# GNN and mixture-of-experts kernel: two elementwise jobs from GpSimd to VectorE, z one item sooner, routing on logits

**Profile.** How to read it: one execution, slowest core, us unless ns; L and a number is a source line. 1 busy time by engine, 2 the same in 40 slices (tenths; PEclk the granted TensorE clock), 3 DMA queues, 4 the chain that set the end, 5 groups by cost and what they waited for, 6 DMA issues and landing times.

```text
span 592.3 us, 9369 instructions
## 1 busy us (share of the span) xinstructions
PE 556.8 (94%) x3023; PEld 481.0 (81%) x3023; DVE 441.0 (74%) x1130; ACT 311.2 (53%) x533; POOL 101.2 (17%) x67
## 2 busy tenths in 40 slices
PE   3999999899999999999999999999999999999697
PEld 3777987887799778987799778987799778997585
DVE  6689666779675994679675994679676993679785
ACT  5322332458535772458535772458435772158674
POOL 2330231320113101320113101320113101110100
PEclk9999999999999989999999989999999989999989
DMA  6100010162104500161103500162104400160141
GB/s 189 36 1 1 0 37 2 36 217 71 35 2 142 177 18 18 35 219 67 35 2 142 177 18 18 35 217 69 36 2 142 142 18 18 40 220 28 39 177 37
DMA packets 25759, 43.15 MB, mean 73 GB/s; under 512 B 1462, under 2 KB 20236, under 8 KB 23820
## 3 DMA queue, kind: packets, MB, share of 16 engines
q1 hardware_dynamic: 25740, 42.91, 22.2%
HBM read 38.45 MB, written 4.46 MB: 72 GB/s over the span
## 4 chain that ended last, share of the span: by engine, by line
PE 62%; DVE 26%; issue 6%; ACT 4%; DMA 1%; DVEq 0%; SPq 0%
PE bank L942 19%; PE bank L944 18%; PE bank L943 18%; DVE scs L552 12%; DVE work L819 7%; PE bank L1068 2%; ACT scs L383 2%; PE bank L961 1%; DVE scr L579 1%; DVE Q L878 1%; ACT work L487 1%; DVE zT_next L552 1%; DVE zT L552 1%; DMA work<-in_adj_dram 1%; PE bank L1075 1%
## 5 line engine op out<-in xcount | busy, mean ns | idle before, releaser
L487 ACT ACTIVATE work<-bank,cols 128x512 f32<-128x512 f32 x128 | 87.0, 680 | 26.2 <-PE bank L944 25.9
L383 ACT ACTIVATE scs<-work 128x512 fp32r<-128x512 f32 (+1 forms) x129 | 82.8, 642 | 25.1 <-DVE work L819 24.3
L552 DVE TENSOR_TENSOR scs<-work,scs 128x512 fp32r<-128x512 f32 x128 | 87.5, 683 | 1.4
L552 DVE TENSOR_TENSOR GT<-bank,GT 128x512 fp32r<-128x512 f32 x48 | 32.3, 688 | 47.5 <-ACT GT L383 47.5
L942 PE MATMUL bank<-M,GT 128*128 128x384 f32 x192 | 65.8, 343 | 0.1
L944 PE MATMUL bank<-M,GT 128*128 128x384 f32 x192 | 65.1, 339 | 0.0
L943 PE MATMUL bank<-M,GT 128*128 128x384 f32 x192 | 65.0, 339 | 0.0
L383 ACT ACTIVATE GT<-bank 128x512 fp32r<-128x512 f32 x48 | 27.7, 594 | 69.7 <-PE bank L944 65.4
L819 DVE TENSOR_TENSOR work<-work,GT 128x512 f32<-128x512 f32 x90 | 61.1, 684 | 2.6 <-ACT work L487 2.1
L333 POOL TENSOR_TENSOR rstd<-ve,nhalf 128x8 f32<-128x8 f32 x16 | 29.6, 1848 | 186.0 <-DVE ve L570 186.0
L878 DVE TENSOR_TENSOR Q<-bank,bias 128x384 f32<-128x384 f32 x64 | 35.5, 556 | 30.6 <-PE bank L944 29.5
(11 more groups left out here) (189 smaller groups left out, 1338.6 us busy)
## 6 DMA issues: line engine op xcount, KB each, us to landing
GT<-comb_rows SPq DMA_DIRECT2D x8, 1536.0 KB, 7.1
Q<-comb_rows SPq DMA_DIRECT2D x16, 512.0 KB, 5.8
GT<-comb_rows SPq DMA_DIRECT2D x7, 1024.0 KB, 6.6
xn<-in_x_dram SPq DMA_DIRECT2D x16, 256.0 KB, 7.7
out_dram<-outs SPq DMA_DIRECT2D x16, 256.0 KB, 2.3
GT<-comb_rows SPq DMA_DIRECT2D x7, 512.0 KB, 4.3
work<-in_adj_dram SPq DMA_DIRECT2D x4, 256.0 KB, 4.7
Q<-in_L_ffn_w_dram SPq DMA_DIRECT2D x2, 512.0 KB, 5.3
```

What stands on the lines that cost most here:

```text
L383: return nc.scalar.activation(dst, src, ACT.Copy)
L487: nc.scalar.activation(hid[:, i % 2, :], bank[UP_BANK[i % 3]][:, :], ACT.Gelu, bias=cols[:, B1_COL + e:B1_COL + e + 1]).then_inc(gelu_done, 1)
L552: return v.tensor_tensor(dst, src, hi.bitcast(FP32), ALU.subtract)
```

**Starting point.**

| what | before |
|---|---|
| median of 3 runs | 593.79 us (593.36 to 595.9) |
| the profiled execution, its span | 594.08 us, 592.3 us |
| mean granted TensorE clock | 0.988 of full |
| TensorE (PE) busy | 556.8 us, 94% |
| VectorE (DVE) busy | 441.0 us, 74% |
| ScalarE (ACT) busy | 311.2 us, 53% |
| GpSimd (POOL) busy | 101.2 us, 17% |

**Computes.**

```python
x = x + gnn(layernorm(x), adj, ...)          # x: 16 x 512 x 128
x = x + moe(layernorm(x), router_w, w1, b1, w2, b2)

def gnn(x0):                                 # 8 Euler steps, dt = 1/8
    h = x0 @ fc_in_w.T + fc_in_b
    for _ in range(8):
        h = h + dt * (alph * 0.5 * (adj @ h - h) + h @ w_eff - h + x0)
    return h

def moe(tokens):                             # 8 experts, the best 2 per token
    probs = softmax(tokens @ router_w.T)
    rw, re = top_k(probs, 2)
    rw = rw / maximum(rw.sum(-1), 1e-12)
    combine = zeros(N, E).at[arange(N)[:, None], re].set(rw)
    out = tokens
    for e in range(8):
        y = gelu(tokens @ w1[e] + b1[e]) @ w2[e] + b2[e]
        out = out + combine[:, e:e + 1] * y
    return out
```

**Modification.**

- GpSimd no longer makes `Q[:, 0] + xg` and the low parts of x0. VectorE makes the first low part of x0 ahead of the last Q tile, the second behind the low part of y2, and the sum behind the low parts of y1. ScalarE makes the high parts of x0 right behind x0. GpSimd keeps the inverse roots and the residual sum.
- The scaling of z begins at item 4 and its transposes stand at item 10 (before: 5 and 11). ScalarE copies the first sample's sum one item sooner.
- Routing takes the two largest logits; the weights of the two come from one tanh of half their difference in place of exp, sum, division and renormalisation: 15 counted steps in place of 23.

```diff
-        RT_OWN = 23
+        RT_OWN = 15
-        Z_SCALE, Z_ITEM = 5, 11
+        Z_SCALE, Z_ITEM = 4, 10
...
@@ gpsimd, iteration
                 if not final:
                     inverse_root(0, g + 1)
-                pool.wait_ge(xg_copied, g + 1)
-                pool.wait_ge(q_ready, T * g + T)
-                nc.gpsimd.tensor_tensor(Q[:, 0], Q[:, 0], xg[:, :, :, :], ALU.add).then_inc(xq_ready, 1)
-                if not final:
-                    low_x0(g + 1)
+                inverse_root(1, g)
...
@@ scalar
-                nc.scalar.activation(rt[:, 1], rt[:, 0], ACT.Exp).then_inc(rt_exp, 1)
+                nc.scalar.activation(rm[:, 4, :], rm[:, 3, :], ACT.Tanh, scale=0.5).then_inc(rt_tanh, 1)
...
-                    if i == ITEMS - 3:
+                    if i == ITEMS - 4:
                         copy_sum(h, 0)
...
                 item_high(h, ITEMS - 1)
-                if g is not None:
-                    route_exp(g)
                 if more:
                     high_x0t(g + 1)
+                elif g is not None:
+                    route_tanh(g)
                 copy_sum(h, 1)
...
                     if p == 0 and not final:
                         scale_x0(g + 1)
-                if not final:
-                    high_x0(g + 1)
+                        high_x0(g + 1)
...
                     if not final:
-                        for k in range(3):
+                        high_gt(g + 1, 0, 0)
+                        route_tanh(g)
+                        for k in range(1, 3):
                             high_gt(g + 1, k, k)
...
@@ vector
+            def low_x0(g, b):
+                dve.wait_ge(x0_hi, GB * g + b + 1)
+                low(x0s[:, 1, :, b], x0[:, :, b], x0s[:, 0, :, b]).then_inc(x0_lo, 1)
...
@@ route_on, parts 0 to 3
+                    routed(h, 4, v.scalar_tensor_tensor(out=rt[:, 5], in0=rt[:, 0], scalar=0.0, in1=rank[:, :, :],
+                                                        op0=ALU.is_equal, op1=ALU.mult))
+                    routed(h, 5, v.tensor_reduce(rm[:, 1, :], rt[:, 5], AX.X, ALU.max))
+                    routed(h, 6, v.tensor_tensor(rt[:, 3], rt[:, 5], per_token(1), ALU.is_equal))
+                    routed(h, 7, v.scalar_tensor_tensor(out=rt[:, 1], in0=rt[:, 3], scalar=MASKED, in1=rt[:, 0],
+                                                        op0=ALU.mult, op1=ALU.add))
+                    v.tensor_reduce(rm[:, 3, :], rt[:, 1], AX.X, ALU.max).then_inc(rt_pre, 1)
...
+                    dve.wait_ge(rt_tanh, h + 1)
+                    v.tensor_scalar(rm[:, 5, :], rm[:, 4, :], -0.5, 0.5, ALU.mult, ALU.add)
+                    routed(h, 12, v.tensor_scalar(rm[:, 6, :], rm[:, 4, :], 0.5, 0.5, ALU.mult, ALU.add))
...
@@ vector, iteration
                     if i == T - 3:
                         low_y2(0)
+                    if not final and i == T - 2:
+                        low_x0(g + 1, 0)
                 low_y2(1)
+                if not final:
+                    low_x0(g + 1, 1)
...
                 low_y1(NT - 1)
+                dve.wait_ge(xg_copied, g + 1)
+                dve.wait_ge(q_ready, T * g + T)
+                v.tensor_tensor(Q[:, 0], Q[:, 0], xg[:, :, :, :], ALU.add).then_inc(xq_ready, 1)
```

More of the change, by code:

```diff
@@ L182, in build @@
         zt_moved = sem("zt_moved")
-        lg_mm, rt_own, rt_pre, rt_exp, comb_ready = (sem(n) for n in ("lg_mm", "rt_own", "rt_pre", "rt_exp", "comb_ready"))
+        lg_mm, rt_own, rt_pre, rt_tanh, comb_ready = (sem(n) for n in ("lg_mm", "rt_own", "rt_pre", "rt_tanh", "comb_ready"))
         rep_mm = sem("rep_mm")
@@ L195, in build @@
         LN_OWN = T + 2
-        RT_OWN = 23
+        RT_OWN = 15
+        MASKED = -3.0e38
         GT_BANK = [2, 3, 0, 1]
@@ L336, in inverse_root @@
                     nc.gpsimd.tensor_tensor(shift[:, :], mv[:, 0, 0, :], rstd[:, 0, :], ALU.mult).then_inc(ln_rstd[0], 1)
[L338 to L342, removed]
             def residual(h):
@@ L455, in high_z, with route_tanh @@
                 high(zt_part(0, b), bank[ZT_BANK[b]][:, :]).then_inc(zt_hi, 1)
-            def route_exp(h):
+            def route_tanh(h):
                 act.wait_ge(rt_pre, h + 1)
-                nc.scalar.activation(rt[:, 1], rt[:, 0], ACT.Exp).then_inc(rt_exp, 1)
+                nc.scalar.activation(rm[:, 4, :], rm[:, 3, :], ACT.Tanh, scale=0.5).then_inc(rt_tanh, 1)
             def move_zt(h):
@@ L649, in _ @@
             for b in range(GB):
-                dve.wait_ge(x0_hi, b + 1)
-                low(x0s[:, 1, :, b], x0[:, :, b], x0s[:, 0, :, b]).then_inc(x0_lo, 1)
+                low_x0(0, b)
                 low_lt(0, [b + 1])
@@ L762, in route_start @@
                 routed(h, 2, v.tensor_reduce(rm[:, 0, :], rt[:, 2], AX.X, ALU.max))
-                v.tensor_tensor(rt[:, 0], rt[:, 2], per_token(0), ALU.subtract).then_inc(rt_pre, 1)
+                routed(h, 3, v.tensor_tensor(rt[:, 0], rt[:, 2], per_token(0), ALU.subtract))
             def route_on(h, part):
                 if part == 0:
[L769 to L774, removed]
-                elif part == 1:
[L776 to L781, removed]
-                elif part == 2:
[L783 to L787, removed]
-                else:
[L789 to L794, removed]
@@ new lines, in route_on @@
+                    v.tensor_reduce(rm[:, 3, :], rt[:, 1], AX.X, ALU.max).then_inc(rt_pre, 1)
+                elif part == 1:
+                    dve.wait_ge(rt_pre, h + 1)
+                    routed(h, 8, v.tensor_tensor(rt[:, 2], rt[:, 1], per_token(3), ALU.subtract))
+                    routed(h, 9, v.scalar_tensor_tensor(out=rt[:, 5], in0=rt[:, 2], scalar=0.0, in1=rank[:, :, :],
+                                                        op0=ALU.is_equal, op1=ALU.mult))
+                    routed(h, 10, v.tensor_reduce(rm[:, 2, :], rt[:, 5], AX.X, ALU.max))
+                    v.tensor_tensor(rt[:, 4], rt[:, 5], per_token(2), ALU.is_equal).then_inc(rt_own, 1)
+                elif part == 2:
+                    dve.wait_ge(rt_tanh, h + 1)
+                    v.tensor_scalar(rm[:, 5, :], rm[:, 4, :], -0.5, 0.5, ALU.mult, ALU.add)
+                    routed(h, 12, v.tensor_scalar(rm[:, 6, :], rm[:, 4, :], 0.5, 0.5, ALU.mult, ALU.add))
+                    v.tensor_tensor(rt[:, 0], rt[:, 3], per_token(5), ALU.mult)
+                    routed(h, 13, v.tensor_tensor(rt[:, 5], rt[:, 4], per_token(6), ALU.mult))
+                else:
+                    routed(h, 14, v.tensor_tensor(rt[:, 4], rt[:, 0], rt[:, 5], ALU.add))
+                    routed(h, 15, v.tensor_copy(cc[:, :, 0:4:2, :].bitcast(F32R), twice(rt[:, 4])))
```

**Estimate beforehand.** TensorE, busy for 94% of the span, was taken to set the pace. Sum: 593.8 - 7.6 (GpSimd) - 5.7 - 2 (logits) + 2 (down product) - 2.5 (clock) - 2 (routing) = 576 us, range 571 to 583.

**Outcome.** New time over old: 0.9551, so faster.

The changed kernel takes 567.16 us (median of 4 runs, 566.71 to 570.15) against 594.85 us before; the ratio is 0.9551, 95% interval 0.9516 to 0.9585. That is 27.7 us less.

What follows compares the result with a forecast made beforehand.

Steps and rivals of the forecast that it cites:

- The GpSimd term: GNN stretch: with GpSimd silent, VectorE's low part of y2 takes 0.68 us again and TensorE's eight waits go, minus 7.6 us.
- the clock term: After the idle stretch of 346 to 350 us: 1.6 us lost at clock 0.59, half counted back, minus 2.5 us.
- the down product: Items: scaling z sooner delays an early down product, plus 2 us over seven passes.
- The logits term: Around the logits: seven waits for low z go, minus 5.7 us; the wait ahead of the output transposes, another 2 us.
- The routing term: Last group only, where TensorE waits for routing: eight steps of 0.26 us fewer, minus 2 us.
- The rival, VectorE passing its new work on: Items: VectorE's new 2.65 us per pass reach TensorE in seven passes, 18.6 against 15.3 us won, about 597 us; slower 0.04.
- The last Q tile: GNN stretch: VectorE's first added subtraction delays this tile by some 0.3 us, covered by the 1.6 us regained.

**Why the direction was right and the size was not.**

The main cause of the 27.7 us: TensorE's short stops, and the half-clock stretches (dips) that followed one kind of them. Where passes are counted, they are the six between the first and the last group. Making z one item sooner alone took 12.4 us off by the medians (595.29 to 582.86 us). Taking GpSimd's sum out of VectorE's way took another 10.4 us off on top of that (582.86 to 572.5 us), and the shorter routing the last 5.3 us (572.5 to 567.16 us). These are medians of three sets of runs, in which the kernel before took 595.29, 594.67 and 594.85 us, so the steps add up to 28.1 and not to 27.7 us. In the traces the same three steps are 11.7, 10.1 and 4.7 us. Terms of the forecast against the two profiled executions, 26.5 us apart:

| term | forecast | in the traces |
|---|---|---|
| VectorE's low part of y2 no longer held by GpSimd | -7.6 us | -9.8 us (8 stretches of 1.23 us) |
| TensorE's two waits around the logits | -7.7 us | -7.2 us (6 passes of 1.2 us) |
| an early down product delayed by scaling z sooner | +2 us | 0 |
| half-clock stretches behind the logits | -2.5 us | -4.7 us (3 of 1.56 us) |
| shorter routing | -2 us | -3.3 us (first pass 1.2, last group 2.1) |
| setup | 0 | -1.2 us |

**The step that failed is the sizing of four terms of the sum, three of them by about 2 us each.** The forecast was 576 us and lies 8.8 us above the 567.16 us measured. All four errors made it too slow. The GpSimd term is 2.2 us of that, the clock term 2.2, the down product 2.0 and the routing 1.3; the setup adds 1.2 us that no term stood for. The logits term was 0.5 us too large, and 0.3 us between the two traces is not placed.

**The GpSimd term was right in its cause and too small by 2.2 us.** It was read as the sum of TensorE's idle time, 0.95 us each. TensorE's timeline of the kernel before at that stop:

```profile
316.26 0.28 PE L944 MATMUL bank<-scs,LT 128*128 128x256 f32 x1
...
317.49 0.38 PE L942 MATMUL bank<-scs,LT 128*128 128x256 f32 x1 [0.95 <-DVE scs L552]
317.71 0.28 PE L943 MATMUL bank<-scs,LT 128*128 128x256 f32 x1
```

Matmuls of this shape otherwise start 0.11 us apart. Here the next one started 1.23 us after the last, and the one behind it 0.22 us later: 1.12 and 0.11 us lost, 1.23 us in all, and the whole stretch became 1.23 us shorter. Here idle time under-read what the stop cost. That the collision was the cause is shown: with GpSimd's sum kept, but started after VectorE's subtraction, the kernel was as fast as with the sum moved (572.37 and 572.5 us). The Trainium skill, "SBUF — State Buffer", section "SBUF: two separate sides", has VectorE operations with two SBUF inputs and GpSimd share one port pair as an exclusive lock, where the loser blocks. The traces agree for the sum: the subtraction started 0.6 us into GpSimd's sum and ended 0.55 us after it, and took 2.32 for 0.68 us. They do not agree for every GpSimd operation: products of VectorE with two SBUF inputs that began within GpSimd's small inverse root took 0.68 to 0.69 us, their usual time.

**The clock was counted at half.** The forecast counted half of the half-clock time back; all of it in the six passes came back. With z alone one item sooner TensorE no longer waits ahead of the logits and no pass of six dips; none does in the three other kernels without that wait either. The kernel before kept the wait and dipped in three passes of six, with the GpSimd part alone it was five, with the routing alone four. With three filler matmuls put into the wait it was one, and that kernel was 4.7 us faster by the medians than the one before, with more work. So the wait let the clock fall, and not the narrow matmuls by themselves. As the filler is wide matmuls, it does not tell idle time from a lack of wide work; and since one dip stayed, the wait is not proved to be the only condition. The Trainium skill, "TensorE: Matmul & The Clock Gate", section "What's actually happening", says the throttled state is the default and activity releases it; the traces agree so far as they show a fall only where TensorE's work had thinned out.

**The delayed down product never appeared.** The forecast set 2 us against making z sooner, with no row behind the price. From the first low part of y2 to the first output sum a pass took 40.32 us with z sooner and 40.31 us without.

**The logits term was nearly right**, with the wrong count: in the last group routing sets the time from the first to the second output sum, 7.29 us with z sooner and without, so only six passes won.

**The routing term was too small by 1.3 us against the trace before**, and more by the timed runs (4.8 us alone, 5.3 us on top of the rest). It left out the first pass, where TensorE waited 0.59 us for the weights and which became about 1 us shorter with the routing changed alone. On top of the other parts it also shortened the low clock of the last group from 6.8 to 3.4 us, and with it the stretch from the second output sum to the end from 34.2 to 33.2 us. In the last group the routing behind the first output sum takes 4.5 us for 6.7 us. The gain is partly taken back there. Timeline of the changed kernel, ScalarE and TensorE:

```profile
530.18 0.21 ACT L447 ACTIVATE rm<-rm 128x8 f32<-128x8 f32 x1 [3.35 <-DVE rm L767]
530.29 0.58 ACT L371 ACTIVATE yT<-bank 128x512 f32<-128x512 f32 x1
...
530.92 0.66 PE L1084 MATMUL bank<-ident,yT 128*128 128x128 f32 x4 [2.17 <-ACT yT L371]
```

ScalarE stands 3.35 us for the tanh's input, the copy of the second sum stands behind it, and TensorE waits 2.17 us for that copy; before it waited 0.69 us there. The full wait comes with the three parts together: with the routing changed alone it stayed at 0.69 us, with the other two parts alone it was 0.94 us.

**The setup's 1.2 us are not the change's.** Its work is the same in all kernels run, and its length to the first low part of y2 varied between 68.1 and 69.6 us.

**The rival, VectorE passing its new work on, did not happen.** The three operations fell into gaps, and the stretch from the first low part of y2 to the first output sum was 1.2 us shorter, not longer. The last Q tile, forecast to come 0.3 us later for the first of them, started 2.71 us after the first low part of y2 in both traces.

**What stays open.** The GpSimd part alone gave 3.7 us only, because half-clock stretches cost 12.7 us in its six passes and not 4.7. One stop was removed, and the dips at another place, about 35 us later, came in more passes and lasted longer. How long a dip lasted went with where it began, in every pass of every trace: in the three passes where the clock fell 0.8 to 1.3 us after the first logits matmul it stayed low for 6.8 us, and in the ten passes of four kernels where it fell 1.5 to 3.1 us after it, for 3.4 us. Why a pass that is 1.2 us shorter brings the fall sooner and in more passes, no run isolates.

**What to carry to other kernels.**

When a VectorE operation takes several times its usual length, look at what GpSimd does in that moment; starting GpSimd's work a little later can be worth as much as moving it. Where TensorE stops for a microsecond amid narrow matmuls, count the stop, the late restart and the half-clock stretch behind it. Parts of a change that meet in the clock do not add: 13.4, 3.7 and 4.8 us alone, each by its ratio, are 21.9 us, and together the three made 26.7 us by the ratio.

**What the hardware showed beyond that.**

Only VectorE operations with both inputs in SBUF were held by GpSimd. With z sooner and GpSimd's sum and low parts started later, VectorE's additions with one input from PSUM took 0.42 us at 307.22 and 312.85 us, within GpSimd's sum and low parts, as they do elsewhere.

It seems to go the other way as well. GpSimd's and VectorE's timelines of the changed kernel:

```profile
294.26 1.65 POOL L334 TENSOR_TENSOR rstd<-ve,nhalf 128x8 f32<-128x8 f32 x1 [10.63 <-DVE ve L559]
...
316.76 2.11 POOL L334 TENSOR_TENSOR rstd<-ve,nhalf 128x8 f32<-128x8 f32 x1 [20.57 <-DVE ve L559]
```

```profile
316.68 0.69 DVE L808 TENSOR_TENSOR work<-work,GT 128x512 f32<-128x512 f32 x1
317.29 0.69 DVE L541 TENSOR_TENSOR scs<-work,scs 128x512 fp32r<-128x512 f32 x1
```

The same inverse root takes 0.46 us longer where VectorE's product of two SBUF tensors began 0.08 us ahead of it. This is so in each of the six passes of this trace (2.10 to 2.11 us), while the one in each GNN stretch between them, beside additions from PSUM, takes 1.65 us. VectorE's next operation began within the inverse root and was not held (0.69 us). No run isolates this, records of GpSimd are rough, and it costs nothing here.

Each half-clock stretch behind the logits cost close to 1.56 us in the kernel before (from the first to the second output sum 9.0 us for 7.45) and up to 3.2 us with the GpSimd part alone. TensorE's stops ahead of one of them, in the kernel before:

```profile
346.93 0.66 PE L1088 MATMUL bank<-ident,yT 128*128 128x128 f32 x4 [0.34 <-ACT yT L383]
348.40 0.39 PE L1068 MATMUL bank<-rts,zT 128*128 128x16 f32 x2 [0.82 <-DVE zT_next L552]
```

Stops of 0.34 and 0.82 us, with transposes and 16-column matmuls around them, stood ahead of the fall in every second pass; in the other passes the same stops were not followed by one.
